# Expert stage of a transformer layer: eight row buffers instead of four, and loops over eight tiles on TensorE and VectorE

## The chip, the cores and the metric

The kernel runs on one core of a Trainium2 chip. The metric is the device time of one execution in microseconds (us), lower is better.

## What is computed

One layer on 16 x 512 tokens of width 256: attention (a chunked delta rule with convolutions and a gate), residual and layer norm, then eight experts of which each token takes two, again with residual and layer norm. The change is in the experts:

```
sorted_tokens = x_flat[sorted_token_idx]
ff_gate = jax.lax.ragged_dot(sorted_tokens, we_gate, group_sizes)
ff_up = jax.lax.ragged_dot(sorted_tokens, we_up, group_sizes)
activated = jax.nn.silu(ff_gate) * ff_up
ff_out = jax.lax.ragged_dot(activated, we_down, group_sizes)
ff_out = ff_out * sorted_weights[:, None]
output_flat = jnp.zeros_like(x_flat).at[sorted_token_idx].add(ff_out)
```

There are 8192 tokens; with two experts each and padding of every expert's list they make NMOE = 136 tiles of 128 rows.

## The kernel before

The kernel has three parts: convolutions of the first projections, the attention stage (a loop over pairs of sequences), and `experts_and_combine`. Each engine has its own program; they are ordered by semaphores. The attention stage has scattered each token's row (256 values, its number and its second expert: 264 values, 132 KB a tile) into `xs_d`, sorted by expert. The expert stage then takes the tiles one by one.

For tile j:
- SyncE (`load`, L1978 to L1982) reads the tile's first row from a table and loads 128 rows into `xb[:, q]`, q = j mod XB. It first waits until tile j - XB has been transposed (`x_turned`) and until VectorE's `place` of tile j - XB is done (`dest_ok`), since both read the same buffer. SyncE's DMAs run on its own queue.
- TensorE transposes the tile (`turn_x`, L2036), ScalarE copies the result's high part (`keep_x`, L2110), VectorE makes the low part (`low_x`). TensorE then multiplies with gate and up weights in three products of parts (`gate_up`, L2058), ScalarE applies silu, VectorE multiplies (`gated`), TensorE transposes the activations (`turn_act`, L2063), ScalarE and VectorE again make high and low parts (`keep_a`, L2115, and `low_a`, L2256), TensorE multiplies with the down weights (`down`, L2070), ScalarE copies the result to `yb` (`keep_y`, L2125; two buffers, free again when the scatter of two tiles before has landed), and GpSimd scatters `yb` to `y_d` (L2019).
- `place` (L2261) on VectorE computes the 128 target rows for that scatter from two columns of `xb` into `dest`, which has four columns.

These steps are staggered. In TensorE's step j stand `down(j-3)`, `turn_x(j+1)`, `turn_act(j-2)` and `gate_up(j)`, in this order; in ScalarE's `keep_x(j+1)`, `keep_a(j-2)`, `silu(j)`, `keep_y(j-2)`; in VectorE's `low_x(j+1)`, `low_a(j-2)`, `gated(j)`, `place(j-1)`. TensorE also reads the expert's number of each tile from a table into registers (`experts`, L2044). Each engine runs some steps unrolled and the rest in a loop on its sequencer: TensorE and VectorE over four tiles (L2091, L2288), SyncE over four, GpSimd over four, ScalarE over two. `x_in[q]` is one semaphore for each buffer, raised by 16 by each load that lands in it.

During the first 24 tiles ScalarE's queue also issues twelve loads of 512 KB each, one every second step (L2146), of the residual `x1_d` that the last part needs. When all tiles are scattered, the last part gathers the two expert results of each token, adds and normalizes.

Of the kernel before, what the change touches and what calls it, by code (L numbers as in the profile page):

```python
# [49 lines left out]
def need(eng, sem, value):  # L50

    if isinstance(value, int) and value <= 0:
        return
    eng.wait_ge(sem, value)
# [19 lines left out]
def conv_and_fir(nc, t):  # L74
# [6 lines left out]
    HALF = P // 2  # L81
    TB, RV, NF, XB, LAG = 8, 4, 3, 4, 4
    QUAD = OCT // 2
    OCTETS = D // OCT
    with ExitStack() as ctx:
        def sb(name, shape, dt=F32):
            return ctx.enter_context(nc.sbuf_tensor("A_" + name, shape, dt))
# [6 lines left out]
        def sem(name):  # L94
            sems.append(nc.alloc_semaphore(name="A_" + name))
            return sems[-1]
# [10 lines left out]

        work = sb("work", [P, XB * CH * SEQ + 2 * SEQ + 3 * (HALF + SEQ) + 3 * SEQ])
        long_sb = [half[:, 0:P * HALF].rearrange("p (b c) -> p b c", b=P)
# [4 lines left out]
        def part(n):  # L114
            place[0] += n
            return work[:, place[0] - n:place[0]]
        x_t = part(XB * CH * SEQ).rearrange("p (u c n) -> p u c n", u=XB, c=CH)
        conv = part(2 * SEQ).rearrange("p (u n) -> p u n", u=2)
# [9 lines left out]
        weights_in = sem("weights_in")  # L128
        x_in = [sem(f"x_in{i}") for i in range(XB)]
        toep_in = [sem(f"toep_in{i}") for i in range(TB)]  # L130
# [28 lines left out]
        with nc.Block() as block:  # L159
            @block.sync  # L160
            def _(sp):
# [4 lines left out]
                for s in range(BATCH + LAG):  # L166
                    if s < BATCH:
                        need(sp, projected, CH * (s - XB + 1))
                        sp.dma_start(x_t[:, s % XB], xd[:, :, s * SEQ:(s + 1) * SEQ]).then_inc(x_in[s % XB], 16)
                    q = s - LAG  # L170
# [242 lines left out]
TOK2, SECOND = D, D + 1  # L413
# [1467 lines left out]
NMOE = TOKENS * TOPK // P + EXTRA  # L1881
# [4 lines left out]
def experts_and_combine(nc, t, keep):  # L1886

    with ExitStack() as ctx:
        def sb(name, shape, dt=F32):
            return ctx.enter_context(nc.sbuf_tensor("C_" + name, shape, dt))  # L1890
# [4 lines left out]
        def sem(name):  # L1895
            return ctx.enter_context(nc.semaphore("C_" + name))
# [4 lines left out]
        def parts(name, shape):  # L1901
            return [sb(f"{name}_{x}", shape, F32R) for x in ("high", "low")]
# [13 lines left out]
        xrow = sb("xrow", [P, NMOE]); xrow_i = sb("xrow_i", [P, NMOE], I32); ex_i = sb("ex_i", [P, NMOE], I32); exc = sb("exc", [P, NMOE]); exb = sb("exb", [P, NMOE])  # L1916
        pad = sb("pad", [P, NEXP]); pad_i = sb("pad_i", [P, NEXP], I32)
        ev = sb("ev", [P, TILES]); wts = sb("wts", [P, TILES, TOPK]); den = sb("den", [P, TILES])
        XB = 4
        xb = sb("xb", [P, XB, ROW]); dest = sb("dest", [P, 4], U32); xt = parts("xt", [P, 2, CH, P]); sg = sb("sg", [P, 2, D]); av = sb("av", [P, 2, D])  # L1920
        avt = parts("avt", [P, 2, CH, P]); yb = sb("yb", [P, 2, D])
        G4 = 4
# [26 lines left out]
        x_in = [sem(f"x_in{i}") for i in range(XB)]; w_high, w_low, x_low, a_low = sem("w_high"), sem("w_low"), sem("x_low"), sem("a_low")  # L1949
# [12 lines left out]
        with nc.Block() as block:  # L1962
# [64 lines left out]
            @block.tensor  # L2027
            def _(pe):
                mm = nc.tensor.matmul
                pe.wait_ge(zero_ok, 1)  # L2030
                mm(ps_y[0][:, 0:NEXP], ones[:], m_acc[:], start=True, stop=True).then_inc(counted, 1)
                pe.wait_ge(w_low, WP)
                pe.wait_ge(pool_c, 7)
                pe.wait_ge(tiles_ok, 2)

                def turn_x(j, q):  # L2036
                    u = q % 2
                    pe.wait_ge(x_in[q], 4 * (j - q) + 16)
                    need(pe, x_low, j - 1)
                    for c in range(CH):  # L2040
                        w = nc.tensor.transpose(ps_x[u][:, c * P:(c + 1) * P], xb[:, q, c * P:(c + 1) * P], ident[:])  # L2041
                    w.then_inc(x_turned, 1)

                def experts(j):  # L2044

                    both = pe.value_load(ex_i[0:1, bass.ds(j, 1)], min_val=0, max_val=NEXP * NEXP - 1)
                    return both % NEXP, both // NEXP

                def products(out, left, right, u, e, done):
                    n_ = 0  # L2050
                    for c in range(CH):
                        for lp, rp in PRODUCTS:
                            w = mm(out, left[lp][:, u, c, :], right[rp][:, bass.ds(e, 1), c, :], start=n_ == 0,  # L2053
                                   stop=n_ == CH * len(PRODUCTS) - 1)
                            n_ += 1
                    w.then_inc(done, 1)

                def gate_up(j, u, e):  # L2058
                    pe.wait_ge(x_low, j + 1)
                    need(pe, act_ok, j - 1)  # L2060
                    products(ps_g[u][:], xt, wgu, u, e, gu_mm)

                def turn_act(j, u):  # L2063
                    pe.wait_ge(act_ok, j + 1)
                    need(pe, a_low, j - 1)
                    for c in range(CH):
                        w = nc.tensor.transpose(ps_a[u][:, c * P:(c + 1) * P], av[:, u, c * P:(c + 1) * P], ident[:])  # L2067
                    w.then_inc(a_turned, 1)

                def down(j, u, e):  # L2070
                    pe.wait_ge(a_low, j + 1)
                    need(pe, y_kept, j - 1)
                    products(ps_y[u][:, 0:D], avt, wd, u, e, y_mm)
                turn_x(0, 0)
                turn_x(1, 1)
                gate_up(0, 0, experts(0)[0])

                def step(j, q):

                    u = q % 2  # L2080
                    e, e_down = experts(j)
                    if not isinstance(j, int) or j > 2:
                        down(j - 3, 1 - u, e_down)
                    if not isinstance(j, int) or j + 1 < NMOE:
                        turn_x(j + 1, (q + 1) % XB)
                    if not isinstance(j, int) or j > 1:
                        turn_act(j - 2, u)
                    gate_up(j, u, e)
                for j in range(1, 3 + XB):
                    step(j, j % XB)  # L2090
                with pe.Fori(1, NMOE // XB - 1) as i:  # L2091
                    for k in range(XB):
                        step(XB * i + 3 + k, (3 + k) % XB)
                step(NMOE - 1, 3)
                for j in range(NMOE - 3, NMOE):
                    if j > NMOE - 3:
                        turn_act(j, j % 2)
                    down(j, j % 2, experts(j)[0])
# [84 lines left out]
            def _(dve):  # L2183
                V = nc.vector
# [65 lines left out]
                def low_x(j, u):  # L2250
                    dve.wait_ge(x_kept, j + 1)
                    need(dve, gu_mm, j - 1)
                    flat = lambda x: x[:, u].rearrange("p c n -> p (c n)")
                    V.tensor_tensor(flat(xt[1]), ps_x[u][:, 0:D], flat(xt[0]), ALU.subtract).then_inc(x_low, 1)  # L2254

                def low_a(j, u):  # L2256
                    dve.wait_ge(a_kept, j + 1)
                    need(dve, y_mm, j - 1)
                    flat = lambda x: x[:, u].rearrange("p c n -> p (c n)")
                    V.tensor_tensor(flat(avt[1]), ps_a[u][:, 0:D], flat(avt[0]), ALU.subtract).then_inc(a_low, 1)  # L2260
                def place(j, q):  # L2261

                    u = q % 2
                    dve.wait_ge(x_in[q], 4 * (j - q) + 16)
                    if not isinstance(j, int) or j > 3:
                        dve.wait_ge(y_out[u], 8 * (j - u) - 16)
                    V.scalar_tensor_tensor(dest[:, q:q + 1], xb[:, q, SECOND:SECOND + 1], ex[:, bass.ds(j, 1)],  # L2267
                                           xb[:, q, TOK2:TOK2 + 1], ALU.is_equal, ALU.add).then_inc(dest_ok, 1)
                for k in range(WP):
                    piece = slice(k * (wide + narrow) // WP, (k + 1) * (wide + narrow) // WP)  # L2270
# [7 lines left out]
                def step(j, k):  # L2278

                    if not isinstance(j, int) or j + 1 < NMOE:  # L2280
                        low_x(j + 1, (k + 1) % 2)
                    if not isinstance(j, int) or j > 1:
                        low_a(j - 2, k % 2)
                    gated(j, k % 2)
                    place(j - 1, (k + 3) % 4)
                for j in range(1, 7):
                    step(j, j % 4)
                with dve.Fori(1, NMOE // 4 - 1) as i:  # L2288
                    for k in range(4):
                        step(4 * i + 3 + k, (3 + k) % 4)  # L2290
                step(NMOE - 1, 3)
                place(NMOE - 1, 3)
                for j in (NMOE - 2, NMOE - 1):
                    low_a(j, j % 2)

# [105 lines left out]
```

## Time and profile before

| | |
|---|---|
| median of 3 runs | 2013.79 us (2001.4 to 2015.77) |
| the profiled execution | 2010.96 us, its span 2009.2 us |
| TensorE busy | 1485.2 us (74%) |
| VectorE busy | 1353.1 us (67%) |
| ScalarE busy | 955.2 us (48%) |
| mean granted TensorE clock | 0.848 |

The span is the time from the first to the last instruction. Engines are PE (TensorE), PEld (its weight loads), DVE (VectorE), ACT (ScalarE), POOL (GpSimd) and SP (SyncE); a q behind a name is the engine's sequencer, which handles register, branch, wait and DMA-issuing instructions. In the rows below a tile's name has C_ in front when it belongs to the expert stage. A wait is named by who waited, then what it waited for.

### The profile page before, as it was taken

To read this page: it belongs to the slowest core of one execution; us is meant where nothing else is said; L and a number is where in the kernel's file an instruction comes from. 1 tells how busy PE (TensorE), PEld (TensorE's weight loads), DVE (VectorE), ACT (ScalarE), POOL (GpSimd) and SP (SyncE) were. 2 spreads that over 40 slices of the span, in tenths; PEclk is the share of its full clock that TensorE was granted. 3 is DMA by queue.
4 is the path that set the end of the run, shared out by engine and by line. 5 is a ranking of instruction groups with operands and counts; after the bars stand their busy time and mean duration, and the time that the engine had idled before them with its cause. 6 is when DMAs were issued, how large, how long until landed. Compare 5 with 4: busy or idle time off the path is not lost. (4 is left out here: it accounts for less than half of the span.)

```text
span 2009.2 us, 40523 instructions
## 1 busy us (share of the span) xinstructions
PE 1485.2 (74%) x12217; PEld 1110.3 (55%) x12218; DVE 1353.1 (67%) x3875; ACT 955.2 (48%) x1990; POOL 442.3 (22%) x473
## 2 busy tenths in 40 slices
PE   6776157869789789797897897774268899999900
PEld 3445036638557467376585574762246677777600
DVE  6995164878887878788878878764643344444478
ACT  5771152453655565556536555514333444444434
POOL 5783200000030210300400303002322233333300
PEclk9998586988889879889878898587689999999955
DMA  5647822133333333432333332325234322222295
GB/s 192 194 161 224 190 43 51 22 72 95 77 83 115 86 95 84 117 94 66 103 95 82 94 98 74 94 77 187 99 107 138 97 87 85 85 87 88 77 346 203
DMA packets 297370, 224.32 MB, mean 112 GB/s; under 512 B 173472, under 2 KB 265632, under 8 KB 296960
## 3 DMA queue, kind: packets, MB, share of 16 engines
q1 hardware_dynamic: 225600, 158.84, 28.0%
q0 software_dynamic: 15232, 43.53, 6.0%
q10 hardware_dynamic: 56384, 19.93, 4.3%
q8 instruction: 93, 1.52, 0.3%
q14 instruction: 61, 0.50, 0.1%
HBM read 130.42 MB, written 91.82 MB: 111 GB/s over the span
## 5 line engine op out<-in xcount | busy, mean ns | idle before, releaser
L2019 POOL DMA_INDIRECT y_d<-C_yb,C_dest x136 | 131.6, 968 | 316.8 <-ACT C_yb L2129 312.8
L1443 DVE SCALAR_TENSOR_TENSOR B_conv<-B_ps_x,B_cw,B_conv 128x511 f32<-128x511 f32 (+2 forms) x192 | 143.5, 747 | 40.8 <-ACT B_conv L1161 35.8
L422 POOL DMA_INDIRECT xs_d<-x,slot_u x128 | 133.3, 1041 | 133.6 <-DVE m_acc L1845 96.8
L688 POOL MEMSET B_z<- 128x256 f32 (+4 forms) x40 | 6.1, 210 | 704.0 <-DMA B_z<-scr_a 704.0
L2254 DVE TENSOR_TENSOR C_xt_low<-C_ps_x,C_xt_high 128x256 fp32r<-128x256 f32 x136 | 57.8, 425 | 142.2 <-ACT C_xt_high L2113 142.2
L745 PE MATMUL B_ps_x<-B_xa,B_wk 128*128 128x512 f32 x128 | 86.9, 818 | 82.2 <-DVE B_sel L1435 44.9
L2248 DVE TENSOR_TENSOR C_av<-C_sg,C_ps_g 128x256 f32<-128x256 f32 x136 | 57.3, 421 | 117.5 <-ACT C_sg L2123 117.5
L2053 PE MATMUL C_ps_g<-C_w_high,C_xt_high 128*128 x272 | 122.1, 449 | 0.3 <-issue 0.3
L1161 ACT ACTIVATE B_conv<-B_ps_x,B_cw 128x512 f32<-128x512 f32 x64 | 43.8, 684 | 162.8 <-PE B_ps_x L745 160.7
L2123 ACT ACTIVATE C_sg<-C_ps_g 128x256 f32<-128x256 f32 x136 | 52.3, 385 | 132.7 <-PE C_ps_g L2053 132.7
L2053 PE MATMUL C_ps_g<-C_w_high,C_xt_low 128*128 x272 | 108.7, 400 | 0.0
L2053 PE MATMUL C_ps_g<-C_w_low,C_xt_high 128*128 x272 | 108.7, 399 | 0.0
L2041 PE MATMUL C_ps_x<-C_ident,C_xb 128*128 128x128 f32 x272 | 58.2, 296 | 63.6 <-DMA C_xb<-xs_d 60.9
L2053 PE MATMUL C_ps_y<-C_w_high,C_avt_high 128*128 x272 | 86.1, 317 | 11.4 <-issue 7.8
L2129 ACT ACTIVATE C_yb<-C_ps_y 128x256 f32<-128x256 f32 x136 | 52.3, 384 | 80.0 <-PE C_ps_y L2053 79.0
L745 PEld LDWEIGHTS B_ps_x<-B_xa,B_wk 128*128 128x128 f32 x128 | 28.9, 249 | 108.5 <-issue 85.4
L1510 DVE TENSOR_TENSOR B_zt<-B_z 128x30 f32<-128x30 f32 (+14 forms) x240 | 80.0, 333 | 12.2 <-DMA B_z<-scr_a 2.8
L1513 DVE TENSOR_TENSOR B_z<-B_z,B_zt 128x30 f32<-128x30 f32 (+14 forms) x240 | 79.9, 333 | 8.2
L355 DVE SCALAR_TENSOR_TENSOR A_work<-A_ps_x,A_cw,A_work 128x511 f32<-128x511 f32 (+2 forms) x96 | 71.6, 746 | 18.9 <-ACT A_work L308 16.5
L1304 ACT ACTIVATE B_hid<-B_ps_x,B_b 128x512 f32<-128x512 f32 x64 | 43.9, 687 | 81.6 <-PE B_ps_x L1003 81.6
L2053 PEld LDWEIGHTS C_ps_y<-C_w_high,C_avt_high 128*128 128x128 f32 x272 | 51.5, 189 | 53.6 <-issue 53.4
L2113 ACT ACTIVATE C_xt_high<-C_ps_x 128x256 fp32r<-128x256 f32 x136 | 52.2, 384 | 52.7 <-PE C_ps_x L2041 48.8
(329 smaller groups left out, 4304.0 us busy)
## 6 DMA issues: line engine op xcount, KB each, us to landing
C_xb<-xs_d SPq DMA_DIRECT2D x136, 132.0 KB, 2.1
C_w_high<-y_d SPq DMA_DIRECT2D x12, 1024.0 KB, 14.3
A_band<-fir_long POOLq DMA_DIRECT2D x32, 256.0 KB, 6.4
A_work<-xT SPq DMA_DIRECT2D x16, 512.0 KB, 5.2
v_d<-A_v_tok SPq DMA_DIRECT2D x16, 512.0 KB, 3.4
short_d<-A_sh_tok SPq DMA_DIRECT2D x16, 512.0 KB, 3.2
B_xa<-xT SPq DMA_DIRECT2D x8, 1024.0 KB, 5.8
B_v_tok<-v_d SPq DMA_DIRECT2D x8, 1024.0 KB, 5.7
```

Of the source, the lines that this page charges most:

```text
L355: nc.vector.scalar_tensor_tensor(conv[:, n % 2, k:], ps_x[n % 2][:, :SEQ - k], cw[:, n % CH, 3 - k:4 - k], conv[:, n % 2, k:], ALU.mult, A ...
L422: pool.indirect_dma_start(t["xs_d"][:, :], bass.IndirectOffsetOnAxis(ap=slot_u[:, c:c + 1], axis=0), x1[:, b, j, :], None).then_inc(done, 16)
L745: i = mm(X[g % 2][:], w[:, c, m * P:(m + 1) * P], xa[:, c, b * SEQ:(b + 1) * SEQ], start=c == 0, stop=c == CH - 1)
L1443: V.scalar_tensor_tensor(conv[:, g % 2, k:], X[g % 2][:, :SEQ - k], cw[:, g // 4, gg % CH, 3 - k:4 - k], conv[:, g % 2, k:], ALU.mult, ALU ...
L1510: V.tensor_tensor(zt[:, 0:left, 0:j], z[:, j + 1:, j:j + 1].to_broadcast([P, left, j]), z[:, j:j + 1, 0:j].to_broadcast([P, left, j]), ALU ...
L1513: V.tensor_tensor(z[:, j + 1:, 0:j], z[:, j + 1:, 0:j], zt[:, 0:left, 0:j], ALU.add).then_inc(solve, 1)
L2019: pool.indirect_dma_start(t["y_d"][:, :], bass.IndirectOffsetOnAxis(ap=dest[:, q:q + 1], axis=0), yb[:, u], None).then_inc(y_out[u], 16)
L2041: w = nc.tensor.transpose(ps_x[u][:, c * P:(c + 1) * P], xb[:, q, c * P:(c + 1) * P], ident[:])
L2053: w = mm(out, left[lp][:, u, c, :], right[rp][:, bass.ds(e, 1), c, :], start=n_ == 0, stop=n_ == CH * len(PRODUCTS) - 1)
L2123: A(sg[:, u], ps_g[u][:, 0:D], ACT.Silu).then_inc(silu_ok, 1)
L2248: V.tensor_tensor(av[:, u], sg[:, u], ps_g[u][:, D:GU], ALU.mult).then_inc(act_ok, 1)
L2254: V.tensor_tensor(flat(xt[1]), ps_x[u][:, 0:D], flat(xt[0]), ALU.subtract).then_inc(x_low, 1)
```

## The change

`XB` becomes 8, so that there are eight row buffers and eight `x_in` semaphores. SyncE's code is unchanged, but its `load(j, q)` now waits for tile j - 8, and its loop goes over eight tiles. The loops of TensorE and VectorE, which name buffers by their position in the loop, go over eight tiles too; ten steps instead of six stand ahead of them and five instead of one behind. `dest` stays at four columns, so `place` gets an index of its own for it. The value to wait for on `x_in[q]` rises by 16 every eight tiles instead of every four. ScalarE's and GpSimd's programs are as before.

```diff
-        XB = 4
+        XB = 8
...
                 def turn_x(j, q):
                     u = q % 2
-                    pe.wait_ge(x_in[q], 4 * (j - q) + 16)
+                    pe.wait_ge(x_in[q], 16 // XB * (j - q) + 16)
...
                 with pe.Fori(1, NMOE // XB - 1) as i:
                     for k in range(XB):
                         step(XB * i + 3 + k, (3 + k) % XB)
-                step(NMOE - 1, 3)
+                for j in range(NMOE - XB + 3, NMOE):
+                    step(j, j % XB)
...
-                    u = q % 2
-                    dve.wait_ge(x_in[q], 4 * (j - q) + 16)
+                    u, d = q % 2, q % 4
+                    dve.wait_ge(x_in[q], 16 // XB * (j - q) + 16)
                     if not isinstance(j, int) or j > 3:
                         dve.wait_ge(y_out[u], 8 * (j - u) - 16)
-                    V.scalar_tensor_tensor(dest[:, q:q + 1], xb[:, q, SECOND:SECOND + 1], ex[:, bass.ds(j, 1)],
+                    V.scalar_tensor_tensor(dest[:, d:d + 1], xb[:, q, SECOND:SECOND + 1], ex[:, bass.ds(j, 1)],
...
-                    place(j - 1, (k + 3) % 4)
-                for j in range(1, 7):
-                    step(j, j % 4)
-                with dve.Fori(1, NMOE // 4 - 1) as i:
-                    for k in range(4):
-                        step(4 * i + 3 + k, (3 + k) % 4)
-                step(NMOE - 1, 3)
-                place(NMOE - 1, 3)
+                    place(j - 1, (k + XB - 1) % XB)
+                for j in range(1, 3 + XB):
+                    step(j, j % XB)
+                with dve.Fori(1, NMOE // XB - 1) as i:
+                    for k in range(XB):
+                        step(XB * i + 3 + k, (3 + k) % XB)
+                for j in range(NMOE - XB + 3, NMOE):
+                    step(j, j % XB)
+                place(NMOE - 1, XB - 1)
```

On SyncE, at the start of the expert stage ahead of its loop, a load is four rows: the read of the table, two register steps, and the DMA. The difference there:

```order
 L1982 DMA C_xb<-xs_d 128x264
+L1981 TENSOR_LOAD C_xrow_i
+L1981 ISA x2
+L1982 ISA
+L1982 DMA C_xb<-xs_d 128x264
+L1981 TENSOR_LOAD C_xrow_i
+L1981 ISA x2
+L1982 ISA
+L1982 DMA C_xb<-xs_d 128x264
```

Two of the four added loads are shown; eight loads instead of four now stand in a row ahead of any wait for `place`.

On TensorE, the end of the fourth step of its loop, before: the last gate products of the step, the branch back, and what follows behind the loop.

```order
L2053 MATMUL C_ps_g0<-C_w_low,C_xt_high 128x512
L2053 MATMUL C_ps_g0<-C_w_high,C_xt_low 128x512
L2091 REGISTER_ALU
L2091 COMPARE_AND_BRANCH
L2046 TENSOR_LOAD C_ex_i
L2046 ISA x2
L2053 ISA
```

The same place of the changed kernel:

```order
L2053 MATMUL C_ps_g0<-C_w_low,C_xt_high 128x512
L2053 MATMUL C_ps_g0<-C_w_high,C_xt_low 128x512
L2046 ISA
L2046 TENSOR_LOAD C_ex_i
L2046 ISA x2
L2053 ISA
L2053 MATMUL C_ps_y0<-C_w_high,C_avt_high 128x256
```

The branch has gone from there; it stands behind the eighth step, and the fifth begins at once with the read of its expert's number.

## Rows read from the trace of the kernel before

**Rows 1.** Busy time of each engine by stretch; instruction counts in brackets.
```profile
core 0: us, PE busy (x) PEld busy (x) DVE busy (x) ACT busy (x) POOL busy (x), PEclk, DMA share, GB/s
...
1471.00:1571.00 100.00, 78.78 (x427) 61.49 (x425) 35.41 (x108) 37.94 (x107) 24.21 (x25) 0.97 0.42 132
1571.00:1899.00 328.00, 307.85 (x1698) 236.36 (x1697) 140.20 (x426) 150.13 (x425) 102.58 (x106) 1.00 0.28 86
...
1911.00:2009.00 98.00, 0.00 (x0) 0.00 (x0) 81.46 (x288) 37.56 (x81) 0.61 (x1) 0.50 0.77 280
```
**Rows 2.** What is known of tile C_xb: loads, and who waited.
```profile
L2041 PE MATMUL C_ps_x<-C_ident,C_xb x272: 270/273/477, 1466.2 to 1899.0; 128*128 128x128 f32 x136
...
  PE C_ps_x L2041: 60.9, 45
```
**Rows 3.** Waits of SyncE's queue, 1471 to 1899 us: total, times, longest.
```profile
SPq L61 <- DVE C_dest L2267: 236.5, 132, 5.9
```
**Rows 4.** Chain of waits in the second part: start, duration, what.
```profile
1700.65 0.44 PE C_ps_x L2041 x2
...
1702.79 0.28 issue
1703.06 0.97 PE C_ps_y L2053 x6
...
1708.97 0.39 ACT C_sg L2123
...
1709.73 0.23 DVE C_dest L2267
...
1710.82 2.07 DMA C_xb<-xs_d
...
1712.94 0.33 PE C_ps_x L2041
```
**Rows 5.** Chain of waits in the first part.
```profile
1517.76 3.21 DMA C_xb<-xs_d
...
1521.01 0.44 PE C_ps_x L2041 x2
...
1528.16 0.44 PE C_ps_x L2041 x2
```
**Rows 6.** Timeline of a step without a load wait; idle before in square brackets.
```profile
1703.87 0.38 PE L2041 MATMUL C_ps_x<-C_ident,C_xb 128*128 128x128 f32 x2
...
1704.15 0.38 ACT L2129 ACTIVATE C_yb<-C_ps_y 128x256 f32<-128x256 f32 x1 [0.94 <-PE C_ps_y L2053]
...
1704.70 0.39 ACT L2118 ACTIVATE C_avt_high<-C_ps_a 128x256 fp32r<-128x256 f32 x1
...
1705.25 0.39 PE L2053 MATMUL C_ps_g<-C_w_low,C_xt_high 128*128 x1
...
1705.27 0.42 DVE L2260 TENSOR_TENSOR C_avt_low<-C_ps_a,C_avt_high 128x256 fp32r<-128x256 f32 x1
1705.29 0.97 POOL L2019 DMA_INDIRECT y_d<-C_yb,C_dest  x1 [2.75 <-ACT C_yb L2129]
1705.48 0.40 PE L2053 MATMUL C_ps_g<-C_w_high,C_xt_low 128*128 x1
...
1705.90 0.38 PE L2053 MATMUL C_ps_y<-C_w_high,C_avt_high 128*128 x1
```
**Rows 7.** Branches of TensorE's two loops: ns min/median/max, first and last start.
```profile
L1129 PEldq COMPARE_BRANCH  x6: 83/3592/3963, 575.8 to 1260.1; - x6
...
L2091 PEldq COMPARE_BRANCH  x32: 79/223/252, 1502.5 to 1899.8; - x32
```
**Rows 8.** Timeline of the first part: ScalarE's queue issues an x1 load.
```profile
1523.98 0.37 ACTq L2146 DMA_DIRECT2D area<-x_d  x1
```
**Rows 9.** DMA queues, 712 to 848 us (one round of the attention loop).
```profile
q8 instruction: 11, 0.18, 0.6%
```
**Rows 10.** Scatter to y_d: issue to landing, 1471 to 1571 us.
```profile
DMA to landing us min/median/max: 2.4/2.6/4.0
```

## The prediction

> **What bounds the kernel now.** I start with busy time by stretch [rows 1]. The expert loop, the only part that the change touches, runs from about 1466 to 1911 us. It has two parts. From 1471 to 1571 us VectorE, which does four operations per tile, does 108 of them: 27 tiles in 100 us, 3.70 us per tile, with TensorE busy 79% and DMA at 132 GB/s. From 1571 to 1899 us it does 426 for 106 tiles: 328 / 106 = 3.09 us per tile, TensorE busy 94%, its clock at 1.00 (the 2.4 GHz level). So TensorE is near its bound in the second part and not in the first.
>
> Next, whom TensorE waits for. The list for the row buffer's tile [rows 2] says that TensorE sat idle 60.9 us before the transposes of xb, 45 times; 31.1 us of its longest case is the start of the stage, before the first tile. The waits of SyncE's queue [rows 3] show the other side: 132 times in 136 loads SyncE itself waited for VectorE's `place` (236.5 us in all). The loads are not slow to transfer, they are late to be issued.
>
> The chain of waits shows why, first in the second part [rows 4]. TensorE's transposes start at 1700.65, and four steps later a wait closes the circle: `C_ps_g` products end, ScalarE's silu at 1708.97, VectorE's `place` at 1709.73, SyncE issues at 1710.82, the load takes 2.07 us, the transposes start at 1712.94. From silu to transposes that is 3.97 us, against one step and one `down`, 2.84 + 0.97 = 3.8 us. The circle is just longer than what covers it. In the first part [rows 5] the load that meets a 512 KB x1 load takes 3.21 us, and transposes that waited stand at 1521.01 and 1528.16: 7.15 us for two tiles.
>
> Last, one step of TensorE that waits for no load [rows 6]: `down` starts at 1703.06 (its row is in [rows 4]), transposes of x at 1703.87, the next `down` at 1705.90. That is 2.84 us. Its last two gate products start at 1705.25 and 1705.48, 0.23 us apart, so TensorE alone could have gone on at 1705.71. What came last is another chain: ScalarE's keep_y, keep_x and keep_a (keep_y at 1704.15, keep_a at 1704.70), then VectorE's low half of the activations, 1705.27 to 1705.69, then TensorE's queue about 0.2 us. So under the load wait lies a floor of 2.84 us, and under that one of 2.65.
>
> **The change, part by part.**
> *Eight buffers.* The load of tile j waits for `place` of tile j-8 instead of j-4. That is four steps, over 11 us, earlier, against 3.97 us that the circle needs and at worst the few us of a slow load. I expect no step to wait for xb after the first tile. The eight loads at the start of the loop are issued one after another by SyncE while TensorE does the first tiles; the first load is not moved.
> *Steps without the load wait.* Every step becomes the one in [rows 6]: 2.84 us. I do not take 2.65, because the ScalarE and VectorE chain is untouched and ends after TensorE.
> *Loop turns.* TensorE's loop over four tiles turns 32 times, the one over eight 15 times. At a turn the sequencer spends 0.22 us on the branch [rows 7]; in [rows 4] the step with a turn has transposes at 1700.65 and `down` at 1703.06, 2.41 us, with 0.28 us of "issue" ahead of `down`, where the step without a turn has 1705.90 - 1703.87 = 2.03. So a turn costs up to 0.38 us; once in eight steps that is 0.05, and the step is 2.89. I take 2.88, since the 0.38 was read on a step whose transposes had also waited. The 17 turns saved are inside this number.
> *Peeled steps.* Ten instead of six ahead of the loop and five instead of one behind; the work is the same. `dest` keeps four columns, and its wait for `y_out` is unchanged. VectorE's and SyncE's longer bodies cost nothing: both wait for ScalarE or for a buffer in every step.
> *Second part:* 106 x 2.88 = 305 us instead of 328: -23 us.
> *First part:* here ScalarE's queue also issues an x1 load every second step, 0.37 us [rows 8]. Fully exposed that would be 0.18 per step, 3.06; nothing exposed, 2.88. I take 2.95, nearer the lower, because the keep chain ends 0.2 us late at most and half of the steps have none: 27 x 2.95 = 80 us instead of 100: -20 us.
> *Behind the loop* (98 us of gathering and normalizing) nothing moves but its start.
>
> Sum: 2010.96 (the profiled run) - 43 = 1968 us. The median shown, 2013.79, is 2.8 above the profiled run, and the three runs span 14 us, so I leave the number at 1968.
>
> Bounds. If the step fell to TensorE's own 2.65, the 133 tiles of both parts would take 352 instead of 428 us: 1935. If the step came out at 3.0 instead of 2.88, 16 us of the 43 would be lost: 1984. If only the idle time that the profile puts on the load in the two parts were gained (60.9 - 31.1 = 29.8 us), 1981.
>
> **What could go otherwise.**
> *TensorE's loop body no longer stays loaded (the rival on the slow side).* Place: the branch of L2091. Two loops of TensorE show both cases [rows 7]: the turn of the loop in the attention stage (L1129) takes 3.59 us in the median and 3.96 at most, the turn of the expert loop 0.22. In the former, 11 instruction packets of 16 KB are loaded during one round of 136 us [rows 9], so its body is loaded anew each time; the expert loop has no such packet from 1571 to 1899 us. The new body has eight tiles with about 32 PE and PEld instructions each (1698 + 1697 for 106 tiles, [rows 1]), 256 plus the sequencer's own, against 128 plus its own. If that is too long, a turn costs 3.4 us more: 15 x 3.4 = 51 us, and 1968 + 51 = 2019. It decides from 43 / 15 = 2.9 us per turn on. With two such stalls per round, 2070. Against it: the old body, too, is well over a hundred instructions long and showed no packet, and the loop that reloads holds 136 us of work, the new one 23. I give 0.08, of which 0.03 for two stalls.
> The Trainium skill speaks against this change here: "Runtime: NRT & Kernel Launch", section "Instruction fetch mechanics", says that a taken branch whose target is outside the current two pages of 16 KiB (256 instructions each) has to fetch it before going on. A body of some 400 instructions touches two or three such pages, so by that rule the rival's 2019 is about an even chance. "Advanced Engine Details and Errata", section "ISA Cache", gives TensorE 128 KB, which would hold it, and with that the time stays at 1968. No run so far has a body of this length.
>
> *The y buffers become the next wait.* There are two of them; keep_y of tile j waits until the scatter of tile j-2 has landed. From keep_y's start to the landing: keep_y at 1704.15, GpSimd's scatter at 1705.29 [rows 6], then 2.5 us from issue to landing, in the first part up to 4.0 [rows 10]. That is 3.6 us, at worst 5.1, and two steps are 5.76. It does not bind by itself; denser traffic in the first part would have to add 0.7 us to the worst case. If each scatter there took 6 us, two steps would take 7.1 us, the first part would gain 4 instead of 20: 1984 us. Chance 0.07.
>
> *Only the second part gains.* The x1 loads and the row loads share the DMA engines, and if they were limited by throughput, deeper buffers would bring nothing from 1471 to 1571 us: 1988 us. Against it: 132 GB/s in [rows 1] is half of what the stage behind the loop moves, 280. Chance 0.05.
>
> **Forecast, range and chances.** My forecast, 1968, has 0.80, its own range 1955 to 1983. The range with bounds and half of the middle rivals is 1950 to 1989. About 1% is what a measurement here can tell from no change, so faster means below 1994: the forecast and both middle rivals, 0.80 + 0.07 + 0.05 = 0.92, of which I take 0.02 off for the run-to-run spread: 0.90. Same is the single reload, 0.05, plus that 0.02: 0.07. Slower is the double reload: 0.03.
>
> **What would show it.** Right: no wait of TensorE for xb after the first tile; SyncE still waiting for `place`, but with loads that land long before use; a tile every 2.9 us in both parts; the expert loop about 43 us shorter; the last wait ahead of `down` VectorE's L2260. Wrong: instruction packets of 16 KB in the expert loop and branches of L2091 of 3 us or more; ScalarE waiting for y_d; a step of 3.0 us and more without a wait for xb, which would say that the chain through ScalarE and VectorE is longer when every step is packed; or a step near 2.65, which would say that TensorE alone bounds it.

## The result, and the profile after

| | before | changed |
|---|---|---|
| median | 2008.94 us (10 runs) | 1950.02 us (9 runs, 1943.86 to 1954.45) |
| ratio | | 0.9701, 95% interval 0.9682 to 0.972 |
| the profiled execution | 2010.96 us | 1949.53 us |

The change makes the kernel 59 us faster. I had forecast 1968 against 2011 of the profiled run, a gain of 43. The direction was right, and so was the reason given for it; the gain came out at 61 us by the profiled runs and 59 by the medians. The forecast was 18 us too high: the measured median lies outside the forecast's own range (1955 to 1983) and at the lower edge of the wide one (1950 to 1989). The sections below find out of what the missing 18 us were made.

Busy time by stretch of the changed kernel, for the same two parts of the expert loop and with the same columns as in [rows 1]:

```profile
1466.00:1541.00 75.00, 72.42 (x421) 57.96 (x420) 34.84 (x106) 36.02 (x106) 24.22 (x25) 1.00 0.57 177
1541.00:1838.00 297.00, 294.67 (x1698) 233.33 (x1698) 139.06 (x425) 145.24 (x425) 102.58 (x106) 1.00 0.31 93
```

TensorE was busy 79% and 94% in the two parts; now it is busy 97% and 99%. The granted clock of the first part went from 0.97 to 1.00. The 0.97 was an average: in the kernel before, two steps of the first part ran at a clock near the lower level, each behind a wait of TensorE for a load, 1.6 us in the one and 1.8 in the other.

```profile
1535.60:1539.80 4.20, 4.20 (x17) 3.63 (x18) 0.89 (x3) 1.16 (x3) 0.55 (x1) 0.59 0.21 63
1559.40:1563.50 4.10, 4.10 (x16) 3.51 (x17) 0.98 (x3) 1.16 (x3) 0.26 (x1) 0.58 0.21 63
```

Each of the two took 4.2 us, where the other steps behind such a wait took 2.7 to 2.9. So about 3 us of what the first part gains is the clock: with the waits for xb gone, no such step is left. The forecast had no term for it.

What the page of the kernel before, and then that of the changed one, says of the chain that ended last:

```profile
PE 10%; DMA 7%; DVE 5%; issue 2%; SPq 2%; ACT 1%; POOL 1%; DVEq 0%; ACTq 0%; POOLq 0%
```

```profile
PE 19%; DVE 4%; DMA 1%; POOL 1%; issue 1%; ACT 0%; SPq 0%; ACTq 0%; POOLq 0%; DVEq 0%
PE C_ps_g L2053 9%; PE C_ps_y L2053 6%; DVE area L2312 2%; PE C_ps_x L2041 1%; PE C_ps_a L2067 1%; POOL xs_d L422 1%; DVE C_lbn L2316 1%; DVE C_w_low L2312 1%; DMA y_d<-C_yb,C_dest 1%; DMA C_w_high<-y_d 0%; DVE C_mv L2320 0%; ACT C_w_low L2
```

DMA had 7% of the span there and TensorE 10%; now DMA has 1% and TensorE 19%.

The tile of the row buffers in the changed kernel, answering to [rows 2]: its transposes (shortest, median and longest in ns, then first and last start), and who waited for it.

```profile
L2041 PE MATMUL C_ps_x<-C_ident,C_xb x272: 270/272/474, 1461.0 to 1838.4; 128*128 128x128 f32 x136
...
  PE C_ps_x L2041: 31.4, 2
```

There are two waits of TensorE left, 31.4 us: 31.1 us ahead of the first tile, which is the start of the stage, and 0.3 us ahead of the second tile. From first to last transposes it is 1838.4 - 1461.0 = 377 us; before it was 1899.0 - 1466.2 = 433. So the loop gave 55 us; some 5 us more lie ahead of the loop, where nothing was changed.

SyncE's queue in the changed kernel, answering to [rows 3]:

```profile
SPq L61 <- DVE C_dest L2269: 180.7, 127, 2.2
```

SyncE still waits for `place` for nearly every load, 127 times. That is no longer bad: the load that it then issues is needed four steps later than it was before.

Last, a step of the changed kernel, answering to [rows 6]; each row is start, duration, engine, line and what.

```profile
1641.83 0.38 PE L2041 MATMUL C_ps_x<-C_ident,C_xb 128*128 128x128 f32 x2
...
1642.02 0.38 ACT L2130 ACTIVATE C_yb<-C_ps_y 128x256 f32<-128x256 f32 x1 [0.54 <-PE C_ps_y L2053]
...
1642.40 0.38 ACT L2114 ACTIVATE C_xt_high<-C_ps_x 128x256 fp32r<-128x256 f32 x1
...
1642.68 0.38 ACT L2119 ACTIVATE C_avt_high<-C_ps_a 128x256 fp32r<-128x256 f32 x1
...
1642.82 0.43 DVE L2255 TENSOR_TENSOR C_xt_low<-C_ps_x,C_xt_high 128x256 fp32r<-128x256 f32 x1 [0.75 <-ACT C_xt_high L2114]
...
1643.16 0.41 DVE L2261 TENSOR_TENSOR C_avt_low<-C_ps_a,C_avt_high 128x256 fp32r<-128x256 f32 x1
...
1643.42 0.40 PE L2053 MATMUL C_ps_g<-C_w_high,C_xt_low 128*128 x1
...
1643.79 0.39 PE L2053 MATMUL C_ps_y<-C_w_high,C_avt_high 128*128 x1
...
1644.60 0.38 PE L2041 MATMUL C_ps_x<-C_ident,C_xb 128*128 128x128 f32 x2
```

From transposes to transposes it is 1644.60 - 1641.83 = 2.77 us, where I had reckoned with 2.84. The order of events is the one of [rows 6]: keep_y, keep_x, keep_a, low_x, low_a, which ends at 1643.57, then `down` at 1643.79. TensorE's last gate product starts at 1643.42. At the spacing of 0.23 us of [rows 6] `down` could have followed at 1643.65, so TensorE waits about 0.14 us for low_a, as foreseen.

### The profile page after: what moved, and what is told of

Read it like the earlier page. It is cut to its first block and busy times, and to the rows that moved or that the text cites. A ratio compares the mean times of both kernels' runs of the same rounds, so it can differ in the third digit from the quotient of the medians.

```text
span 1947.8 us, 40303 instructions
## 1 busy us (share of the span) xinstructions
PE 1458.0 (75%) x12217; PEld 1098.0 (56%) x12218; DVE 1352.4 (69%) x3875; ACT 947.6 (49%) x1990; POOL 438.7 (23%) x473
## 5 line engine op out<-in xcount | busy, mean ns | idle before, releaser
L2053 PE MATMUL C_ps_y<-C_w_low,C_avt_high 128*128 x272 | 76.3, 281 | 0.0
L2053 PE MATMUL C_ps_y<-C_w_high,C_avt_low 128*128 x272 | 76.3, 281 | 0.0
```

## The experiments

**The distance of the load.** Is the early issue of the load the gain, or are the longer loops? The first two experiments keep all of the changed kernel but make SyncE wait for a nearer tile.

```diff
                 def load(j, q):
-                    hold(sp, x_turned, j - XB + 1)
-                    hold(sp, dest_ok, j - XB + 1)
+                    hold(sp, x_turned, j - 4 + 1)
+                    hold(sp, dest_ok, j - 4 + 1)
```

> The changed kernel with one edit: SyncE's load of tile j waits again for the transposes and the place of tile j-4, as it did with four buffers. Eight buffers and loops over eight tiles stay. Theory A (the early issue of the load is the whole gain): the old circle is back, place, load, transposes, gate products, silu, place, about 6.2 us for two tiles, so the time is that of the kernel before, 2003 to 2010 us, with at most 6 us gained by the 17 saved turns. Theory B (a good part comes from the longer loops, with half the turns on TensorE, VectorE and SyncE): well under 2000 us, at 1975 if it is half.

Measured: 2004.85 us, ratio to before 0.998 (0.9954 to 1.0007). The whole gain is gone, and by the interval the saved turns of the loops brought at most 9 us and perhaps nothing. From first to last transposes the profile has 1900.4 - 1466.8 = 434 us, as the kernel before has 433. The chain of waits of this kernel shows the circle in full:

```profile
1701.44 0.44 PE C_ps_x L2041 x2
...
1703.64 0.40 ACT C_sg L2124
...
1704.40 0.22 DVE C_dest L2269
...
1705.50 2.05 DMA C_xb<-xs_d
...
1707.59 0.44 PE C_ps_x L2041 x2
```

Transposes at 1701.44, silu at 1703.64, `place` at 1704.40, the next load at 1705.50, its transposes at 1707.59: 6.15 us for two tiles. This is a clearer form of what I said of [rows 4]: the load of tile j+3 is released in the step of tile j, whose gate products stand behind the transposes of tile j+1. As long as the pieces of this circle keep their order and their lengths, two steps cannot be shorter than 6.15 us.

With 5 in place of 4 in the same two lines:

> As e1, but the load waits for tile j-5. Theory A: the circle now spans three steps instead of two, 6.2 / 3 = 2.1 us a step, and in the first part 7.2 / 3 = 2.4, both under the 2.75 us that the step takes without a load wait. So one tile more of distance brings the whole gain: 1948 to 1955 us. Rival (each tile of distance brings its share): a quarter of the 59 us, about 1995 us.

Measured: 1949.01 us, ratio 0.970 (0.9649 to 0.975). One tile of distance brings everything. In its profile:

```profile
L2041 PE MATMUL C_ps_x<-C_ident,C_xb x272: 270/272/446, 1458.8 to 1836.9; 128*128 128x128 f32 x136
...
  PE C_ps_x L2041: 31.6, 1
```

378 us from first to last transposes, as in the changed kernel, and one wait of TensorE, the start. Distance beyond five brings nothing that these times can tell. This kernel still has eight buffers; one with only five was not measured.

**What bounds the step now.** In [rows 6] and in the step above, low_a ends last ahead of `down`. The next kernel serves the activations first on all three engines. ScalarE's edit is shown; TensorE's (`turn_act` ahead of `turn_x`) and VectorE's (`low_a` ahead of `low_x`) are the same swap.

```diff
                 def step(j, u):
-                    if not isinstance(j, int) or j + 1 < NMOE:
-                        keep_x(j + 1, 1 - u)
                     if not isinstance(j, int) or j > 1:
                         keep_a(j - 2, u)
+                    if not isinstance(j, int) or j + 1 < NMOE:
+                        keep_x(j + 1, 1 - u)
```

> The changed kernel with the activations served ahead of the next tile's x in each step: TensorE turn_act before turn_x, ScalarE keep_a before keep_x, VectorE low_a before low_x. If what ends last ahead of down is the chain keep_y, keep_x, keep_a, low_a (2.75 us a step against 2.65 of TensorE alone), it becomes about 0.3 us shorter and TensorE alone bounds: up to 0.10 x 130 = 13 us in all steps and some more in the first part, where the x1 issue sits in the same chain: 1932 to 1940 us. If TensorE and its sequencer already bound the step, no change: 1950 us. A step may also get a new wait, of gate_up for low_x, which now comes 0.3 us later but is needed a step later: no loss expected.

Measured: 1924.35 us, ratio 0.9566 (0.9528 to 0.9604): 26 us under the changed kernel, where I had expected 10 to 18. Its second part, with the same columns, and a step:

```profile
1539.00:1814.00 275.00, 273.81 (x1700) 238.23 (x1698) 138.81 (x425) 145.49 (x425) 102.82 (x106) 1.00 0.33 101
```

```profile
1641.34 0.33 PE L2053 MATMUL C_ps_y<-C_w_high,C_avt_high 128*128 x1
...
1642.10 0.38 PE L2067 MATMUL C_ps_a<-C_ident,C_av 128*128 128x128 f32 x2
...
1642.69 0.39 ACT L2119 ACTIVATE C_avt_high<-C_ps_a 128x256 fp32r<-128x256 f32 x1
...
1642.97 0.38 ACT L2114 ACTIVATE C_xt_high<-C_ps_x 128x256 fp32r<-128x256 f32 x1
...
1643.20 0.42 DVE L2261 TENSOR_TENSOR C_avt_low<-C_ps_a,C_avt_high 128x256 fp32r<-128x256 f32 x1 [0.69 <-ACT C_avt_high L2119]
...
1643.69 0.40 PE L2053 MATMUL C_ps_g<-C_w_high,C_xt_low 128*128 x1
...
1643.93 0.29 PE L2053 MATMUL C_ps_y<-C_w_high,C_avt_high 128*128 x1
```

low_a now starts at 1643.20 and ends at 1643.62, before TensorE's last gate product has started. `down` starts at 1643.93, 0.24 us after that gate product, which is the spacing of the products themselves, so `down` waits for nothing. From `down` to `down` it is 1643.93 - 1641.34 = 2.59 us, and the second part takes 275 / 106 = 2.59 on average. The chain was the bound, and TensorE's own floor is not the 2.65 us that I had worked out from [rows 6].

The same swap on the kernel before, with its four buffers:

> The kernel before (four buffers) with the same swap as e3. With four buffers the circle through the load bounds the step, not the keep chain. The swap takes turn_act, 0.22 us, out of the circle of two steps, so 0.11 us a step, about 12 to 15 us: 1994 to 1998 us. If instead the keep chain bounded the step before, it would gain what e3 gains, 10 to 18 us plus; the trace tells the two apart: TensorE must still wait for xb in most steps.

Measured: 1997.98 us, ratio 0.9939 (0.9915 to 0.9963): 10 us by the medians, 12 by the ratio, near the 12 to 15 expected from the circle, where the same edit brings 26 with eight buffers. Inside the stage the profile shows less, 1884.5 - 1457.6 = 427 us from first to last transposes against 433, which is 6 us; nearly all the rest of the difference of the two profiles lies ahead of the loop. The tile of the row buffers there:

```profile
L2041 PE MATMUL C_ps_x<-C_ident,C_xb x272: 271/273/477, 1457.6 to 1884.5; 128*128 128x128 f32 x136
...
  PE C_ps_x L2041: 54.7, 33
  PEld C_ps_x L2041: 49.0, 92
```

TensorE still waits for xb, before 33 transposes and 92 weight loads: the shorter chain only shortens the circle by `turn_act`. The edit brings less than half of its worth as long as another circle bounds the step.

Which of the three swaps counts? In the next kernel TensorE has its own order back:

```diff
+                    if not isinstance(j, int) or j + 1 < NMOE:
+                        turn_x(j + 1, (q + 1) % XB)
                     if not isinstance(j, int) or j > 1:
                         turn_act(j - 2, u)
-                    if not isinstance(j, int) or j + 1 < NMOE:
-                        turn_x(j + 1, (q + 1) % XB)
```

> e3 with TensorE's own order restored (turn_x before turn_act): only ScalarE and VectorE serve the activations first. If the gain of e3 lies in keep_y, keep_a, low_a no longer standing behind keep_x and low_x, all of it stays: 1922 to 1930 us. If it lies in TensorE's order, 1945 to 1950 us.

Measured: 1927.77 us, ratio 0.9595 (0.9558 to 0.9631). Nearly the whole gain is in the order of ScalarE and VectorE. Whether TensorE's order adds 3 us can't be told from these intervals; the profiles say that it does. Over the 106 steps of the second part this kernel takes 1823.16 - 1544.78 = 278.4 us and the one with all three swaps 1813.85 - 1538.94 = 274.9, and the steps differ in the same way in every round. That stretch repeats within 0.6 us in kernels that were profiled twice (296.96 and 296.89 us in the changed kernel).

**How long may TensorE's loop be?** The rival on the slow side was that the doubled body has to be loaded again at each turn. The branch of the changed kernel (shortest, median, longest in ns):

```profile
L2091 PEldq COMPARE_BRANCH  x15: 76/218/259, 1513.8 to 1827.8; - x15
```

218 ns in the median, against 223 in [rows 7]. The body did not become too long. To find where it does, three kernels build on the one with the swap:

```diff
-                with pe.Fori(1, NMOE // XB - 1) as i:
-                    for k in range(XB):
-                        step(XB * i + 3 + k, (3 + k) % XB)
-                for j in range(NMOE - XB + 3, NMOE):
+                with pe.Fori(0, 7) as i:
+                    for k in range(16):
+                        step(16 * i + 11 + k, (3 + k) % XB)
+                for j in range(123, NMOE):
```

> e3 with TensorE's loop over sixteen tiles, 7 rounds instead of 15; the other engines as in e3. The body doubles again. In e3 a step with a turn takes 2.8 us and the others 2.53, so if the body stays loaded, 8 turns fewer give 2 us: 1922 us, and the branch stays near 0.22 us. If a body of that length has to be loaded again at each turn, the branch takes 3.5 us or more as in the attention loop, and 7 of them cost up to 7 x 3.4 = 24 us: 1945 us.

> As e6 with thirty-two tiles in TensorE's loop, 3 rounds. Loaded: branch near 0.22 us, about 1922 us. Not loaded: branch of 3.5 us and instruction packets of 16 KB all through the loop, up to 10 us slower.

> As e6 with forty-eight tiles, 2 rounds, so one branch back. The attention loop's body, which is loaded anew each round, has about as many instructions as this one (some 2300 records a round there, some 50 a tile here). If what counts is the length of the body, this one must show a branch of 3.5 us and the shorter ones need not. If even this one shows 0.22 us, length is not what makes the attention loop reload.

The other two have 3 rounds of 32 tiles and 2 rounds of 48. Measured: 1920.27 us for 16 tiles, ratio 0.9576 (0.9542 to 0.9611); one time each for the others, 1910.43 and 1921.87. The branch in the kernels over 16, 32 and 48 tiles, in this order:

```profile
L2091 PEldq COMPARE_BRANCH  x7: 76/218/252, 1529.6 to 1776.5; - x7
```

```profile
L2091 PEldq COMPARE_BRANCH  x3: 76/228/252, 1563.5 to 1726.7; - x3
```

```profile
L2091 PEldq COMPARE_BRANCH  x2: 79/1871/3663, 1608.7 to 1738.4; - x2
```

The last branch of each loop is not taken (the 76 to 79 ns). The taken ones cost 0.21 to 0.26 us up to 32 tiles and 3.66 us at 48, much like the 3.59 us in the median that the attention loop pays in [rows 7]. The instruction packets of 16 KB in the second round of the loop over 48 tiles, from 1612 to 1738 us:

```profile
q8 instruction: 10, 0.16, 0.6%
```

The loop over 48 tiles loads its code anew in its second round. The profiles of the loops over 16 and 32 tiles have no such packet in their later rounds (1530 to 1776 and 1570 to 1726 us). The slow branch costs more than its own length. The transposes around it and the 10 us behind it, with the columns of [rows 1]:

```profile
1608.42 0.38 PE L2041 MATMUL C_ps_x<-C_ident,C_xb 128*128 128x128 f32 x2
...
1615.54 0.63 PE L2041 MATMUL C_ps_x<-C_ident,C_xb 128*128 128x128 f32 x2
```

```profile
1612.00:1622.00 10.00, 8.32 (x37) 7.39 (x38) 2.15 (x6) 2.92 (x8) 1.94 (x2) 0.66 0.14 35
```

The next transposes start at 1619.79. The two steps take 11.4 us, where they take 5.4 at a turn with a fast branch: TensorE stood still, and then the granted clock was 0.66 for a while. So one turn with a reload costs 6 us here, of which the branch is 3.4.

The single time of 1910 for 32 tiles was surprising, so that kernel was timed again:

> The kernel of e7 again (the swap of e3, TensorE's loop over thirty-two tiles), now timed. By its loop (345.4 us from first to last transposes, against 349.3 in e6 and 350.7 in e3) it should be 3 to 6 us under e3: 1918 to 1921 us. If the single time of e7, 1910, was not chance, 1911 us.

Measured: 1924.71 us (1917.75 to 1934.44), ratio 0.9592 (0.9541 to 0.9642). The 1910 was chance: it is the same kernel, and its two profiles differ by 11.8 us in the start of the loop (1453.1 and 1464.9) and by 3.3 us in the first part, hardly in the second. Turns of TensorE's loop are worth too little to be told by the times. The profiles show them: a step with a turn takes 2.8 us, one without 2.5 to 2.6, and over the 106 steps of the second part loops of 8, 16 and 32 tiles take 274.9, 272.2 and 272.1 us (271.5 in the other profile).

**The few us ahead of the loop.** Two kernels were profiled a second time, without any edit.

> The kernel before, unchanged, for a second profile. The first had the expert loop's first transposes at 1466.2 us and the last at 1898.8. If the few us by which the starts of the loop differ between all the profiles (1453 to 1467 us) are spread of the stages ahead, this one may start anywhere there, and the loop itself must take 433 us within 3. If the start moves with the number of buffers, it must be near 1466 again.

> The changed kernel, unchanged, for a second profile: the loop from first to last transposes takes 377 us within 3, as in the first (1461.0 to 1838.3), and its start lies anywhere from 1453 to 1467 us.

Their transposes, the kernel before and then the changed one:

```profile
L2041 PE MATMUL C_ps_x<-C_ident,C_xb x272: 270/273/475, 1466.7 to 1899.6; 128*128 128x128 f32 x136
```

```profile
L2041 PE MATMUL C_ps_x<-C_ident,C_xb x272: 270/272/474, 1460.4 to 1836.9; 128*128 128x128 f32 x136
```

In these two kernels the loop itself repeats within 1 us: 432.9 and 376.5. The starts repeat too, 1466.7 and 1460.4, but they don't go with the number of buffers: the kernel with four buffers and the swap starts at 1457.6, the one with eight buffers and a distance of four at 1466.8. They don't go with the kernel either, since the two profiles of the loop over 32 tiles start it 11.8 us apart. The profiles show where a part of the difference comes from. The second to fifth rounds of the attention loop take 136 to 137 us each, but in some executions one of them takes 140.6 or more at a lower granted clock. Two rounds of the kernel before, with the columns of [rows 1]:

```profile
848.80:985.20 136.40, 114.49 (x1129) 84.97 (x1131) 111.79 (x349) 74.41 (x146) 20.79 (x23) 0.87 0.35 94
985.20:1125.90 140.70, 120.35 (x1131) 90.80 (x1133) 111.91 (x349) 74.81 (x146) 20.87 (x23) 0.83 0.34 90
```

Both profiles of the kernel before have one such round, both of the changed kernel have none; of the two of the loop over 32 tiles the slower has one. That is 4 of the 5 us by which the changed kernel started its expert loop earlier in the first profiles. The code of the attention stage is the same in all of them. Why the granted clock was lower in one round is not shown.

## Why the prediction was right in direction and too small in size

- *What bounds the kernel: the late issue of the load.* Right, and shown by the first two experiments: the gain is there or not there with one number in SyncE's waits. That the circle is "just longer than what covers it" was right too, in the second part; I described it against one step and a `down` and not as 6.15 us for two steps, but by both one tile more of distance is enough.
- *No wait for xb after the first tile.* Right but for one short one, 0.3 us ahead of the second tile.
- *The step that failed: "Steps without the load wait. Every step becomes the one in [rows 6]: 2.84 us", and 2.88 with the turns.* The measured mean is 297 / 106 = 2.80 us in the second part and 2.80 in the first (27 steps, from the transposes at 1465.7 to those at 1541.3), where I had 2.88 and 2.95. The term that was mis-sized is this 2.84, because the one step that I read was not a typical one. Just ahead of it VectorE turned its own loop, and low_x started late, 1.06 us after the transposes at 1703.87. VectorE's branch and low_x in that step of the kernel before:

```profile
L2288 DVEq COMPARE_BRANCH  x1: 56/56/56, 1703.5 to 1703.5; - x1
```

```profile
1704.93 0.43 DVE L2254 TENSOR_TENSOR C_xt_low<-C_ps_x,C_xt_high 128x256 fp32r<-128x256 f32 x1 [1.14 <-ACT C_xt_high L2113]
```

The changed kernel has that once in eight steps; there it reads:

```profile
L2290 DVEq COMPARE_BRANCH  x1: 56/56/56, 1650.1 to 1650.1; - x1
```

```profile
1650.26 0.38 PE L2041 MATMUL C_ps_x<-C_ident,C_xb 128*128 128x128 f32 x2
...
1651.32 0.42 DVE L2255 TENSOR_TENSOR C_xt_low<-C_ps_x,C_xt_high 128x256 fp32r<-128x256 f32 x1 [0.97 <-ACT C_xt_high L2114]
...
1651.66 0.41 DVE L2261 TENSOR_TENSOR C_avt_low<-C_ps_a,C_avt_high 128x256 fp32r<-128x256 f32 x1
...
1652.29 0.38 PE L2053 MATMUL C_ps_y<-C_w_high,C_avt_high 128*128 x1
```

  Here low_x starts at 1651.32, 1.06 us after the transposes, and `down` 2.03 us after them, exactly as in [rows 6]. In the step at 1641.83 low_x starts after 0.99 us and `down` after 1.96. The step with VectorE's turn takes 2.84 us, those without any turn 2.75 to 2.81 and mostly under 2.78, and this repeats in every round. So 0.07 us of a term that enters 133 times was the turn of a loop, which comes once in eight steps: some 8 us.
- *Loop turns, 0.38 us.* Too high: steps with a turn of TensorE's loop take 2.9 us in the changed kernel, 0.15 over the others. The 0.38 was read on a step whose transposes had waited for xb, as the prediction itself says. That the sequencer is ahead of TensorE when it has not stood at that wait is a likely reason, which no run tests.
- *First part, 2.95 a step.* Too high by 4 us in all, 75.6 instead of 80. It was built on the same 2.88. The issue of an x1 load does cost something: steps with one take 2.9 us, those between them 2.67. Of the 24 us that this part gained, some 3 are the two steps at the lower clock, for which the forecast had no term.
- *Sum.* Second part 297 instead of 305, first part 75.6 instead of 80: 12 of the 18 us. Of the rest, 5 us is the start of the loop, 1461.0 instead of 1466.2, and 1 us lies behind it. Neither goes with the change: 4 of the 5 us are the slow round of the attention loop that the profile of before happened to have. That part of the miss is chance.
- *The bound of 1935 from TensorE's own 2.65 us.* Its mechanism was refused for the right reason, the chain through ScalarE and VectorE ends last, which the kernel with the three swaps shows by taking it away. Its size was wrong: without the chain the step is 2.59.
- *Rival: the loop body no longer stays loaded.* It did not come true at eight tiles. The branch that it feared does come, 3.66 us at 48 tiles, so the length at which this loop reloads lies between 32 and 48 tiles and not between 4 and 8. The price was too low: a turn with a reload costs 6 us and not 3.4, since the granted clock behind the stall was 0.66. The Trainium skill ("Runtime: NRT & Kernel Launch", section "Instruction fetch mechanics") has a taken branch fetch its target when that lies outside a window of two pages of 256 instructions. The runs do not agree: a round over eight tiles shows some 400 records of TensorE, and bodies of two and four times that length, longer than two such pages, stayed loaded. The Trainium skill's 128 KB for TensorE with 256 instructions in 16 KB ("Advanced Engine Details and Errata", section "ISA Cache") make 2048 instructions, an estimate from that page. That agrees with where the branch became slow, between some 1570 and 2360 records in a round.
- *Rival: the y buffers become the next wait.* It did, but only for a moment. In the changed kernel ScalarE waits for y_d in two steps. The one in the first part reads

```profile
1501.00 0.38 PE L2041 MATMUL C_ps_x<-C_ident,C_xb 128*128 128x128 f32 x2
...
1501.99 0.38 ACT L2130 ACTIVATE C_yb<-C_ps_y 128x256 f32<-128x256 f32 x1 [1.26 <-DMA y_d<-C_yb,C_dest]
```

  with keep_y 0.99 us after the transposes instead of 0.20, and 3.69 us to the next transposes, at 1504.69. It had waited 1.26 us for a scatter to land. The other stands in the second part, at 1792.91, and takes 3.61 us; the second profile of the same kernel has only this one. Each costs about 0.9 us. With the swap, where steps are shorter, steps of 3.1 us and more with such a wait are four in the loop over 16 tiles, and one and five in the two profiles of that over 32. So two y buffers are barely enough, and that is where the 3.3 us between the first parts of those two profiles come from.
- *Rival: only the second part gains.* Did not come true: the first part gained 24 us of 100, the second 31 of 328, while DMA moved 177 GB/s instead of 132 in the first.

## What to carry to other kernels

A ring of buffers is deep enough when its circle of release, issue, transfer and use, divided by the steps that it spans, is shorter than the step; work that out before adding buffers, since here one tile more of distance was worth as much as four. When the wait goes, the price of a step must be read from several steps that don't wait, and not from the one behind a loop's turn: 0.07 us counts 133 times. Then look at the order in which the engines serve two chains: the one that the next step needs first should go first, and such an edit shows its full value only after the wait above it is gone (26 us instead of 10). A wait that is taken away can also give back clock, as the two steps at 0.58 to 0.59 show.

## What was not expected of the hardware

- A taken branch on TensorE's sequencer costs 0.21 to 0.26 us with bodies of 4, 8, 16 and 32 tiles, and 3.66 us with 48. A body of eight tiles shows about 400 records of TensorE in a round. Behind the branch of 3.66 us the granted clock was 0.66 over 10 us, and the turn cost 6 us in all.
- In the kernel before, the two steps at a granted clock of 0.58 to 0.59 followed idle times of TensorE of 1.6 and 1.8 us; gate products there start 0.43 us apart instead of 0.23.
- TensorE sustains this step, 16 products and transposes with their weight loads, in 2.59 us on average, although the spacing of single products in a step that waits suggests 2.65.
- The stages ahead, unchanged in all kernels, ended anywhere from 1453 to 1467 us in the profiles, among other things because one round of the attention loop took 140.6 us at a clock of 0.83 in some and 136 to 137 at 0.87 in the others. A difference of a few us between two single profiles says nothing unless it is read inside the stage that was changed.
